# Finish stage of a two-block kernel: the rounding in whole tiles, the output product two steps back, rows loaded ahead of outputs

## The chip, the cores and the metric

The kernel runs on one core of one Trainium2 chip. That core has five engines that run side by side, each with its own queue of instructions: TensorE (PE in the profile, its weight loads PEld), VectorE (DVE), ScalarE (ACT), GpSimd (POOL) and SyncE (SP, which here only issues transfers). They wait for each other through semaphores. The metric is the device time of one execution in microseconds. Before the change three runs gave 1432.92, 1434.32 and 1435.97 us, median 1434.32.

## The reference, cut to what matters

Two transformer-like blocks act on 8 sequences of 1024 tokens with 128 features. The change touches the end of the second block only: the output of a gated delta-rule attention is normed per head and projected, and beside it a feed-forward layer with 352 hidden features runs whose inputs are rounded to a 4-bit grid in blocks of 16.

```python
GRID = [0, 0.5, 1, 1.5, 2, 3, 4, 6]
MID  = [0.25, 0.75, 1.25, 1.75, 2.5, 3.5, 5]

def fp4_quant_dequant(x):                 # blocks of 16 along the last dimension
    xb = x.reshape(..., 16)
    scale = max(max(|xb|) / 6, 1e-12)
    xn = xb / scale
    return GRID[searchsorted(MID, |xn|)] * sign(xn) * scale

# attention's end, o is [tokens, 4 heads, 32]
o = o * rsqrt(mean(o * o, axis=-1) + 1e-5) * rms_w
x_attn = o.reshape(tokens, 128) @ Wo

# feed-forward, xq and the weights already rounded
h = silu(xq @ w_gate.T) * (xq @ w_up.T)          # [tokens, 352]
x_ffn = fp4_quant_dequant(h) @ w_down_q.T
out = x + x_attn + x_ffn
```

## The kernel before, in words

The kernel is written out engine by engine. It runs in passes, with a barrier between them: set-up, turning the input, token mixing, experts, projections (`project_pass`), the delta rule over 32 chunks (`delta_pass`), and the finish (`finish_pass`). The change touches the last one, and the pieces of it that `delta_pass` already does for the first two tiles.

The finish works on 16 tiles of 512 tokens. A tile's hidden values are one array `hid_f` of 128 partitions by 4 x 352 = 1408 columns. For a tile t the work is a chain of stages:

- `load` (SP, L2255 and L2258): attention outputs into `o_in`, rounded rows into `x_in`. For the first two tiles `x_in` was loaded earlier.
- `up_proj` (PE, L2132) in two parts, for subtiles 0 and 1 and for 2 and 3: gate and up products into two banks each. `silu` (ACT, L2139 and L2141) empties the banks, also in two parts. `join` (DVE, L2155) multiplies both into `hid_f`.
- the rounding: `max_h`, `scale_h`, `invert_h`, `divide_h`, `negate_h` on DVE, then `size_h` on ACT (an Abs at L2147 and a Relu at L2149, into the single buffers `h_size` and `h_over`), then `add_h` (L2186), `subtract_h` (L2192) and `multiply_h` (L2199) on DVE. `divide_h`, `size_h`, `add_h`, `subtract_h` and `multiply_h` run in halves of 704 columns, so ScalarE can start on half 0 while VectorE divides half 1, and VectorE can add half 0 while ScalarE sizes half 1.
- the attention outputs: `square_o` (ACT, L2315), `sum_o` and `mean_o` (DVE, L2338 and L2344), `invert_o` (POOL, L2246), `divide_o` and `back_o` (DVE, L2352 and L2358).
- `turn_h` (PE, L2280) transposes the rounded tile into three banks, `copy_h` (ACT, L2322) copies them to `hT`, `project` (PE, L2290 to L2295) adds residual, attention and feed-forward products into `fin_f`, `finish` (ACT, L2327) copies that to `result`, `store` (SP, L2262) writes it out.

What sets the order is `sweep`. Each engine has a list of pairs (lag, stage); in step s it runs, in the order of the list, each stage for tile s - lag. The lists are the order in the program; each engine takes its instructions in this order. For steps 0 to 3 and after step 15 the steps are written out, between them a loop does two steps in a round. `not_begun` leaves a stage out for tiles 0 and 1, whose feed-forward up to the rounding is done inside `delta_pass` (`ffn_beside` on DVE, two calls of `size_h` on ACT).

In `finish_pass` before the change ACT's list squares the outputs of tile s-1, copies the turned tile s-2, empties the first up products of s, sizes s-1, finishes s-2, and empties the second up products of s. DVE's list has lag 1 throughout: in one step it joins a tile, norms its attention outputs and does its whole rounding.

Of the kernel before, what the change touches and what calls it, by code (L numbers as in the profile page):

```python
# [24 lines left out]
ALU = mybir.AluOpType  # L25
# [3 lines left out]
P = 128  # L29
# [1683 lines left out]
def delta_pass(nc, w, kept, ffn):  # L1713

    with ExitStack() as ctx:
# [54 lines left out]
        def _(block):  # L1770
# [120 lines left out]
            def _(act):  # L1891
# [20 lines left out]
                def step(k):  # L1912
                    if k + AHEAD < CHUNKS:
                        copy_gram(k + AHEAD)
                    act.wait_ge(mid_done, WARM + k + 1)
                    act.wait_ge(out_done, WARM + k)
                    act.activation(mid[:, :, :], ps_m[:, 0:B, :], ACT.Copy).then_inc(mid_ready, 1)
                    act.wait_ge(read_q, WARM + k + 1)
                    act.wait_ge(st_done, WARM + k + 1)
                    act.activation(ST[:, :, :], ps_st[:, 0:B, :], ACT.Copy).then_inc(st_ready, 1)  # L1920
                    if (k + 1) % CG:
                        copy_t(k + 1)
                    if k >= 2:
# [7 lines left out]
                    if k in (CHUNKS - 5, CHUNKS - 4):  # L1931
                        ffn.size_h(act, 0, 0, k - (CHUNKS - 5))

# [13 lines left out]
                for h in range(2):  # L1947
                    ffn.size_h(act, 1, 1, h)

            @block.vector  # L1950
            def _(dve):
# [51 lines left out]
                def ffn_beside(k):  # L2003
# [7 lines left out]
                    if k == CHUNKS - 6:  # L2011
                        ffn.divide_h(dve, 0, 0, 0)
                        ffn.divide_h(dve, 0, 0, 1)
                        ffn.negate_h(dve, 0, 0)
                    if k == CHUNKS - 4:
                        ffn.join(dve, 1, 1)
                        ffn.add_h(dve, 0, 0, 0)
                    if k == CHUNKS - 3:
                        ffn.add_h(dve, 0, 0, 1)
                        ffn.subtract_h(dve, 0, 0, 0)  # L2020
                        ffn.subtract_h(dve, 0, 0, 1)
                    if k == CHUNKS - 2:
                        ffn.multiply_h(dve, 0, 0, 0)
                        ffn.multiply_h(dve, 0, 0, 1)
                        ffn.max_h(dve, 1, 1)
                    if k == CHUNKS - 1:
                        ffn.scale_h(dve, 1, 1)
                        ffn.invert_h(dve, 1, 1)
                        ffn.divide_h(dve, 1, 1, 0)
                        ffn.divide_h(dve, 1, 1, 1)  # L2030
                        ffn.negate_h(dve, 1, 1)
                        ffn.add_h(dve, 1, 1, 0)
                        ffn.add_h(dve, 1, 1, 1)
                        ffn.subtract_h(dve, 1, 1, 0)
                        ffn.subtract_h(dve, 1, 1, 1)
                        ffn.multiply_h(dve, 1, 1, 0)
                        ffn.multiply_h(dve, 1, 1, 1)

# [47 lines left out]
class Ffn:  # L2086
# [25 lines left out]

    def half(self, a, h):
        return a[:, 2 * h:2 * h + 2, :]

    def flat(self, u):
        return self.hid[u][:, :, :].rearrange("p j f -> p (j f)")

    def grouped(self, u, h):
        return self.half(self.hid[u], h).rearrange("p j (g k) -> p j g k", k=FP4)  # L2120

    def spread(self, a, h):
        return a[:, :].rearrange("p (j g) -> p j g", j=SUBS)[:, 2 * h:2 * h + 2, :].unsqueeze(3)\
                      .to_broadcast([P, 2, self.NB, FP4])

# [16 lines left out]

    def size_h(self, act, t, u, h):
        act.wait_ge(self.h_scaled, 2 * t + h + 1)
        if not (isinstance(t, int) and t == 0):
            act.wait_ge(self.h_ready, 2 * (t - 1) + h + 1)
        act.activation(self.half(self.size, h), self.half(self.hid[u], h), ACT.Abs).then_inc(self.h_sized, 1)  # L2147
        act.wait_ge(self.h_sized, 2 * t + h + 1)
        act.activation(self.half(self.over, h), self.half(self.size, h), ACT.Relu, scale=FP4_SHIFT,  # L2149
                       bias=self.minus_c[:, 0:1]).then_inc(self.h_over, 1)  # L2150
# [7 lines left out]
    def max_h(self, dve, t, u):  # L2158
        dve.wait_ge(self.joined, t + 1)
        if not (isinstance(t, int) and t == 0):  # L2160
            dve.wait_ge(self.h_ready, 2 * t)
        dve.tensor_reduce(self.h_scale[:, :], self.flat(u).rearrange("p (g k) -> p g k", k=FP4), AX, ALU.max,
# [20 lines left out]
    def add_h(self, dve, t, u, h):  # L2183
        dve.wait_ge(self.h_over, 2 * t + h + 1)
        x = self.half(self.hid[u], h)
        dve.scalar_tensor_tensor(x, self.half(self.over, h), FP4_SHIFT * FP4_ONE, x, ALU.add, ALU.add)\  # L2186
           .then_inc(self.round_chain, 1)

    def subtract_h(self, dve, t, u, h):
        dve.wait_ge(self.round_chain, 4 * t + 1 + h)  # L2190
        x = self.half(self.hid[u], h)
        dve.scalar_tensor_tensor(x, self.half(self.over, h), FP4_SHIFT * FP4_ONE, x, ALU.add, ALU.subtract)\  # L2192
           .then_inc(self.round_chain, 1)

    def multiply_h(self, dve, t, u, h):
        dve.wait_ge(self.round_chain, 4 * t + 3 + h)
        dve.wait_ge(self.h_chain, 4 * t + 4)
        x = self.grouped(u, h)
        dve.tensor_tensor(x, x, self.spread(self.h_scale, h), ALU.mult).then_inc(self.h_ready, 1)  # L2199

# [9 lines left out]
def finish_pass(nc, w, kept, ffn, out):  # L2210

    with ExitStack() as ctx:
# [28 lines left out]
        def _(block):  # L2241
# [28 lines left out]
            def _(pe):  # L2270
# [13 lines left out]
                def project(t, u):  # L2284
# [4 lines left out]
                    for j in range(SUBS):  # L2289
# [4 lines left out]
                        for c, (at, n) in enumerate(FCH):  # L2294
# [3 lines left out]

                sweep(pe, TILES, [(2, turn_h), (0, not_begun(up_proj, (0, 1))), (2, project),
                                  (0, not_begun(up_proj, (2, 3)))])  # L2300

            @block.scalar
            def _(act):
# [3 lines left out]
                def size_h(t, u):  # L2307
                    for h in range(2):
                        ffn.size_h(act, t, u, h)

# [13 lines left out]
                def finish(t, u):  # L2324
# [4 lines left out]
                act.wait_ge(ffn.c_set, 1)  # L2329
                sweep(act, TILES, [(1, square_o), (2, copy_h), (0, not_begun(silu, (0, 1))),  # L2330
                                   (1, not_begun(size_h)), (2, finish), (0, not_begun(silu, (2, 3)))])

            @block.vector
            def _(dve):
# [52 lines left out]

                sweep(dve, TILES, [(1, not_begun(join)), (1, sum_o), (1, not_begun(max_h)), (1, mean_o),
                                   (1, not_begun(scale_h)), (1, not_begun(invert_h)), (1, not_begun(divide_h, 0)),
                                   (1, not_begun(divide_h, 1)), (1, not_begun(negate_h)), (1, divide_o), (1, back_o),  # L2390
                                   (1, not_begun(add_h, 0)), (1, not_begun(add_h, 1)), (1, not_begun(subtract_h, 0)),
                                   (1, not_begun(subtract_h, 1)), (1, not_begun(multiply_h, 0)),
                                   (1, not_begun(multiply_h, 1))])


# [21 lines left out]
```

## Time and profile before

| what | value |
|---|---|
| median of three runs | 1434.32 us (1432.92 to 1435.97) |
| profiled execution, own time | 1432.13 us |
| profiled execution, span of the trace | 1430.4 us |
| finish stage in the trace | 1210.06 to the end |
| busy over the whole span | PE 88%, PEld 70%, DVE 86%, ACT 63%, POOL 11% |
| mean granted TensorE clock | 0.958 of full speed |

The span runs from the first to the last instruction; the execution's own time is 1.7 us longer. Busy shares over the whole span mix passes with different limits, so the finish stage is read by itself: in a table of busy time by stretch, in the timeline, and in the groups of instructions by line and shape. In the timeline a row gives start, duration, engine, line, operation, output and input with their shapes, a count where equal neighbours are merged, and in brackets the idle time of the engine before it with what ended it.

### The profile page before, as it was taken

What the parts mean: (1) busy time and instruction counts of PE and PEld (TensorE: products, weight loads), DVE (VectorE), ACT (ScalarE), POOL (GpSimd) and SP (SyncE); (2) the same over time, 40 slices, a digit from 0 to 9 for tenths busy, and PEclk for the clock granted to TensorE, in tenths of its full rate; (3) what the DMA queues carried; (4) which work ended last, traced back from release to release, by engine and by line L of the source; (5) the groups of instructions that cost most, each with busy time, mean ns of one, the idle gap of its engine ahead of it and who ended that gap; (6) DMA issues with size and microseconds to landing.
All of it is one profiled execution on the core that took longest, in us unless ns stands there. A gap on an engine that the chain in (4) does not pass through costs nothing. (4 is left out here: it accounts for less than half of the span.)

```text
span 1430.4 us, 48558 instructions
## 1 busy us (share of the span) xinstructions
PE 1262.7 (88%) x18856; PEld 999.1 (70%) x18856; DVE 1235.3 (86%) x2664; ACT 902.3 (63%) x1665; POOL 153.1 (11%) x99
## 2 busy tenths in 40 slices
PE   5899979999999999999998799995688886788886
PEld 4676756777777777777776688874587775567665
DVE  6777539999999999999998699982999995599996
ACT  3575228877777777777776688873144324477674
POOL 3341000000000000000002132231000000222211
PEclk9899999999999999999999899997699998899999
DMA  9000013434433333433433145455267642111220
GB/s 248 19 1 1 7 33 103 119 125 123 121 120 119 119 121 120 119 119 121 122 121 82 57 143 169 141 182 157 82 218 217 193 151 87 59 57 53 66 66 23
DMA packets 148703, 153.94 MB, mean 108 GB/s; under 512 B 11712, under 2 KB 102176, under 8 KB 148640
## 3 DMA queue, kind: packets, MB, share of 16 engines
q1 hardware_dynamic: 141760, 148.10, 34.4%
q10 hardware_dynamic: 6880, 5.10, 1.1%
q8 instruction: 28, 0.46, 0.1%
q14 instruction: 35, 0.29, 0.1%
HBM read 114.88 MB, written 34.08 MB: 104 GB/s over the span
## 5 line engine op out<-in xcount | busy, mean ns | idle before, releaser
L1230 ACT ACTIVATE glu_a<-moe_a,b1s 128x512 f32<-128x512 f32 x256 | 176.2, 688 | 118.4 <-PE moe_a L1130 71.1
L1283 DVE TENSOR_TENSOR glu_a<-glu_a,gate_row 128x512 f32<-128x512 f32 x256 | 174.9, 683 | 0.1
L1307 DVE TENSOR_TENSOR a_lo<-glu_a,a_hi 128x512 fp32r<-128x512 f32 x192 | 131.2, 684 | 2.6 <-PE moe_y L1158 2.6
L1128 PE MATMUL moe_a<-x_hi,w_hi 128*128 128x512 f32 x256 | 129.2, 505 | 4.7 <-DVE w_lo L1292 4.7
L1206 ACT ACTIVATE a_hi<-glu_a 128x512 fp32r<-128x512 f32 x192 | 120.4, 627 | 3.5 <-DVE glu_a L1283 3.2
L1130 PE MATMUL moe_a<-x_hi,w_lo 128*128 128x512 f32 x256 | 100.5, 392 | 0.0
L1129 PE MATMUL moe_b<-x_lo,w_hi 128*128 128x512 f32 x256 | 100.2, 392 | 0.0
L1129 PE MATMUL moe_a<-x_lo,w_hi 128*128 128x512 f32 x256 | 100.2, 391 | 0.0
L1130 PE MATMUL moe_b<-x_hi,w_lo 128*128 128x512 f32 x256 | 100.1, 391 | 0.0
L1128 PE MATMUL moe_b<-x_hi,w_hi 128*128 128x512 f32 x256 | 100.0, 391 | 0.0
L1235 ACT ACTIVATE keyT<-moe_b,b1s 128x512 f32<-128x512 f32 x128 | 88.2, 689 | 0.6 <-PE moe_b L1130 0.6
L2246 POOL TENSOR_TENSOR o_inv<-o_m,minus_half 128x16 f32<-128x16 f32 x16 | 46.3, 2895 | 388.3 <-DVE o_m L2344 388.3
L1235 ACT ACTIVATE b_raw<-moe_b,b1s 128x512 f32<-128x512 f32 x128 | 87.8, 686 | 0.0
L1275 DVE SCALAR_TENSOR_TENSOR glu_a<-glu_a,keyT 128x512 f32<-128x512 f32 x128 | 87.5, 684 | 0.1
L1275 DVE SCALAR_TENSOR_TENSOR glu_a<-glu_a,b_raw 128x512 f32<-128x512 f32 x128 | 87.5, 683 | 0.0
L478 POOL TENSOR_TENSOR rs<-stats_var,minus_half 128x60 f32<-128x60 f32 (+1 forms) x2 | 11.0, 5504 | 656.3 <-DVE stats_var L470 656.3
L1156 PE MATMUL moe_y<-a_hi,w_hi 128*128 128x512 f32 x192 | 75.8, 395 | 5.0 <-DVE a_lo L1307 5.0
L1648 PE MATMUL prj<-nT_hi,conv_hi 128*128 128x512 f32 x192 | 78.7, 410 | 1.6 <-DVE nT_lo L1541 1.6
L1649 PE MATMUL prj<-nT_lo,conv_hi 128*128 128x512 f32 x192 | 77.3, 403 | 0.0
L1650 PE MATMUL prj<-nT_hi,conv_lo 128*128 128x512 f32 x192 | 77.0, 401 | 0.0
L1978 DVE TENSOR_TENSOR tinv<-tinv,solve_prod 128x60 f32<-128x60 f32 (+15 forms) x248 | 75.1, 339 | 1.3
L1128 PEld LDWEIGHTS moe_a<-x_hi,w_hi 128*128 128x128 f32 x256 | 48.3, 189 | 39.4 <-issue 16.7
(299 smaller groups left out, 3298.3 us busy)
## 6 DMA issues: line engine op xcount, KB each, us to landing
gate_row<-gate_scratch SPq DMA_DIRECT2D x256, 256.0 KB, 3.2
kqg_in<-kq_scratch SPq DMA_DIRECT2D x32, 256.0 KB, 2.9
kq_in<-kq_scratch SPq DMA_DIRECT2D x32, 256.0 KB, 2.6
acc<-in_L_attn_inputs SPq DMA_DIRECT2D x8, 512.0 KB, 6.7
kq_scratch<-q_out SPq DMA_DIRECT2D x16, 256.0 KB, 2.3
xq_scratch<-qT SPq DMA_DIRECT2D x16, 256.0 KB, 2.1
v_scratch<-v_rows SPq DMA_DIRECT2D x16, 256.0 KB, 2.4
k_scratch<-k_out SPq DMA_DIRECT2D x16, 256.0 KB, 2.8
```

Source lines behind the costliest of these rows:

```text
L1128: pe.matmul(bank[:, :], w1_hi[:, e, s, :], hi, start=True, stop=False)
L1129: pe.matmul(bank[:, :], w1_hi[:, e, s, :], lo, start=False, stop=False)
L1130: return pe.matmul(bank[:, :], w1_lo[:, e, s, :], hi, start=False, stop=True)
L1206: act.activation(a_hi[i % 3][:, :], glu_a[e % 4][:, :], ACT.Copy).then_inc(a_hi_ready, 1)
L1230: act.activation(glu_a[e % 4][:, :], ps_a[u][:, :], ACT.Gelu_apprx_sigmoid, bias=w["b1"][:, 0, e:e + 1]).then_inc(a_glu, 1)
L1235: act.activation(b_raw[u][:, :], ps_b[u][:, :], ACT.Identity, bias=w["b1"][:, 1, e:e + 1])\
L1275: dve.scalar_tensor_tensor(a, a, GLU_LIMIT, b_raw[u][:, :], ALU.min, ALU.mult)\
L1283: dve.tensor_tensor(a, a, gate_row[e % 4][:, :], ALU.mult).then_inc(weighted, 1)
L1307: dve.tensor_tensor(a_lo[i % 2][:, :], glu_a[e % 4][:, :], a_hi[i % 3][:, :], ALU.subtract)\
L1648: pe.matmul(by_batch(bank), hi, nT_hi[u][:, :, shifted], start=start, stop=False)
L1649: pe.matmul(by_batch(bank), hi, nT_lo[u][:, :, shifted], start=False, stop=False)
L1650: return pe.matmul(by_batch(bank), lo, nT_hi[u][:, :, shifted], start=False, stop=stop)
```

## The change

The halves go: `divide_h`, `size_h`, `add_h`, `subtract_h`, `multiply_h` each become one operation of 1408 columns, and their semaphores count tiles instead of halves. The lists of `finish_pass` are put in another order:

- DVE: `divide_o` and `back_o` move from lag 1 to lag 2 and to the front of the step; `add_h`, `subtract_h`, `multiply_h` move from lag 1 to lag 2, behind `join`; max to negate come last.
- ACT: `square_o` moves from lag 1 at the front to lag 0 behind the second `silu`; `size_h` comes last; `finish` comes straight after `copy_h` and ahead of the second `silu`.
- PE: the first `up_proj` comes ahead of `turn_h`.
- SP: in `load` the rows `x_in` are requested ahead of the outputs `o_in`.

In `delta_pass` the two halves of `size_h` for tile 0, one after chunk 27 and one after chunk 28, become one call after chunk 27, and the whole `add_h` waits until chunk 29.

The core of the diff (the new forms of `add_h`, `subtract_h`, `multiply_h` follow that of `divide_h`):

```diff
-    def size_h(self, act, t, u, h):
-        act.wait_ge(self.h_scaled, 2 * t + h + 1)
+    def size_h(self, act, t, u):
+        act.wait_ge(self.h_scaled, t + 1)
         if not (isinstance(t, int) and t == 0):
-            act.wait_ge(self.h_ready, 2 * (t - 1) + h + 1)
-        act.activation(self.half(self.size, h), self.half(self.hid[u], h), ACT.Abs).then_inc(self.h_sized, 1)
+            act.wait_ge(self.h_ready, t)
+        act.activation(self.size[:, :, :], self.hid[u][:, :, :], ACT.Abs).then_inc(self.h_sized, 1)
...
-    def divide_h(self, dve, t, u, h):
+    def divide_h(self, dve, t, u):
         dve.wait_ge(self.h_chain, 4 * t + 3)
-        x = self.grouped(u, h)
-        dve.tensor_tensor(x, x, self.spread(self.h_inv, h), ALU.mult).then_inc(self.h_scaled, 1)
+        x = self.grouped(u)
+        dve.tensor_tensor(x, x, self.spread(self.h_inv), ALU.mult).then_inc(self.h_scaled, 1)
...
                 def load(t, u):
                     cols = bass.ds(TILE * t, TILE)
-                    wait_free(sp, divided, t, 1)
-                    sp.dma_start(by_chunk(o_in[u][:, :]), chunks_of(kept["o"], t, u)).then_inc(o_loaded[u], 16)
                     if not (isinstance(t, int) and t < BEGUN):
                         wait_free(sp, ffn.up, t, SUBS)
                         sp.dma_start(ffn.x_in[u][:, :], kept["xq"][:, cols]).then_inc(ffn.x_loaded[u], 16)
+                    wait_free(sp, divided, t, 1)
+                    sp.dma_start(by_chunk(o_in[u][:, :]), chunks_of(kept["o"], t, u)).then_inc(o_loaded[u], 16)
...
-                sweep(pe, TILES, [(2, turn_h), (0, not_begun(up_proj, (0, 1))), (2, project),
+                sweep(pe, TILES, [(0, not_begun(up_proj, (0, 1))), (2, turn_h), (2, project),
                                   (0, not_begun(up_proj, (2, 3)))])
...
-                sweep(act, TILES, [(1, square_o), (2, copy_h), (0, not_begun(silu, (0, 1))),
-                                   (1, not_begun(size_h)), (2, finish), (0, not_begun(silu, (2, 3)))])
+                sweep(act, TILES, [(0, not_begun(silu, (0, 1))), (2, copy_h), (2, finish),
+                                   (0, not_begun(silu, (2, 3))), (0, square_o), (1, not_begun(size_h))])
...
-                sweep(dve, TILES, [(1, not_begun(join)), (1, sum_o), (1, not_begun(max_h)), (1, mean_o),
...
+                sweep(dve, TILES, [(2, divide_o), (2, back_o), (1, sum_o), (1, mean_o), (1, not_begun(join)),
+                                   (2, not_begun(add_h)), (2, not_begun(subtract_h)), (2, not_begun(multiply_h)),
...
```

How the instructions stand on three engines, before and after. Line numbers of the changed file differ; the names are the same.

On ScalarE, step 3 of the finish stage, before: `o_sq` and the sizing belong to tile 2, `hT` and `result` to tile 1, `gated` and `lifted` to tile 3.

```order
L2315 ACTIVATE o_sq<-o_in 128x512
L2322 ACTIVATE hT<-fin_h 128x512 x2
L2322 ACTIVATE hT<-fin_h 96x512
L2139 ACTIVATE gated<-fin_g 128x352
L2141 ACTIVATE lifted<-fin_u 128x352
...
L2147 ACTIVATE h_size<-hid_f 128x704
L2149 ACTIVATE h_over<-h_size,minus_c 128x704
...
L2327 ACTIVATE result<-fin_f 128x512
L2139 ACTIVATE gated<-fin_g 128x352
L2141 ACTIVATE lifted<-fin_u 128x352
```

The same step on ScalarE in the changed kernel; `o_sq` now belongs to tile 3.

```order
L2126 ACTIVATE gated<-fin_g 128x352
L2128 ACTIVATE lifted<-fin_u 128x352
...
L2308 ACTIVATE hT<-fin_h 128x512 x2
L2308 ACTIVATE hT<-fin_h 96x512
L2313 ACTIVATE result<-fin_f 128x512
L2126 ACTIVATE gated<-fin_g 128x352
L2128 ACTIVATE lifted<-fin_u 128x352
...
L2301 ACTIVATE o_sq<-o_in 128x512
L2134 ACTIVATE h_size<-hid_f 128x1408
L2136 ACTIVATE h_over<-h_size,minus_c 128x1408
```

The sizing has moved from ahead of `result` to the end of the step, behind `result`, the second pair of up products and the square.

On VectorE, the first step after the loop, before; every row belongs to tile 15.

```order
L2155 TENSOR_TENSOR hid_f<-gated,lifted 128x1408
L2338 TENSOR_REDUCE o_m<-o_sq 128x16
L2162 TENSOR_REDUCE h_scale<-hid_f 128x88
...
L2181 TENSOR_TENSOR hid_f<-hid_f,h_inv 128x704 x2
L2176 TENSOR_SCALAR h_scale<-h_scale 128x88
L2352 TENSOR_TENSOR o_rows<-o_in,o_inv 128x512
L2358 STREAM_TRANSPOSE oN<-o_rows 128x512
L2186 SCALAR_TENSOR_TENSOR hid_f<-h_over,hid_f 128x704 x2
L2192 SCALAR_TENSOR_TENSOR hid_f<-h_over,hid_f 128x704 x2
L2199 TENSOR_TENSOR hid_f<-hid_f,h_scale 128x704 x2
```

The same step on VectorE in the changed kernel: the rows of `o_rows`, `oN` and of lines 2173, 2179 and 2186 belong to tile 14, the others to tile 15.

```order
L2338 TENSOR_TENSOR o_rows<-o_in,o_inv 128x512
L2344 STREAM_TRANSPOSE oN<-o_rows 128x512
L2324 TENSOR_REDUCE o_m<-o_sq 128x16
L2330 SCALAR_TENSOR_TENSOR o_m<-q_norm,o_m 128x16
L2142 TENSOR_TENSOR hid_f<-gated,lifted 128x1408
L2173 SCALAR_TENSOR_TENSOR hid_f<-h_over,hid_f 128x1408
L2179 SCALAR_TENSOR_TENSOR hid_f<-h_over,hid_f 128x1408
L2186 TENSOR_TENSOR hid_f<-hid_f,h_scale 128x1408
L2149 TENSOR_REDUCE h_scale<-hid_f 128x88
...
L2168 TENSOR_TENSOR hid_f<-hid_f,h_inv 128x1408
L2163 TENSOR_SCALAR h_scale<-h_scale 128x88
```

The last three operations of the rounding now stand between a tile's join and its own maximum, and the product and transpose of the outputs stand first.

On SyncE, the first transfers of the finish stage, before.

```order
L2255 DMA o_in<-o_scratch 128x4x128 x3
L2258 DMA x_in<-xq_scratch 128x512
L2262 DMA out<-result 128x4x128
L2255 DMA o_in<-o_scratch 128x4x128
L2258 DMA x_in<-xq_scratch 128x512
```

The same on SyncE in the changed kernel.

```order
L2245 DMA o_in<-o_scratch 128x4x128 x2
L2243 DMA x_in<-xq_scratch 128x512
L2245 DMA o_in<-o_scratch 128x4x128
L2249 DMA out<-result 128x4x128
L2243 DMA x_in<-xq_scratch 128x512
```

The first row load has moved ahead of the third output load, and every later one ahead of its step's output load.

## Rows read from the trace of the kernel before

**Rows 1.** Busy time by stretch: us, PE, PEld, DVE, ACT, POOL busy (instructions), TensorE clock, DMA

```profile
1234.56:1405.71 171.15, 145.22 (x879) 115.86 (x877) 164.83 (x222) 123.28 (x222) 37.62 (x13) 0.97 0.19 59
```

**Rows 2.** Timeline, VectorE: multiply_h of tile 2 and of tile 15

```profile
1246.00 1.69 DVE L2199 TENSOR_TENSOR hid_f<-hid_f,h_scale 128x704 f32<-128x704 f32 x2
...
1417.13 1.69 DVE L2199 TENSOR_TENSOR hid_f<-hid_f,h_scale 128x704 f32<-128x704 f32 x2
```

**Rows 3.** Timeline, the last tile from its turn to its result

```profile
1418.87 2.82 PE L2280 MATMUL fin_h<-ident,hid_f 128*128 128x128 f32 x12 [5.97 <-DVE hid_f L2199]
...
1421.73 0.59 ACT L2322 ACTIVATE hT<-fin_h 96x512 f32<-96x512 f32 x1 [0.26 <-PE fin_h L2280]
1422.42 0.46 PE L2290 MATMUL fin_f<-acc,ident 128*128 128x128 f32 x2 [0.73 <-issue]
...
1427.16 0.60 ACT L2327 ACTIVATE result<-fin_f 128x512 f32<-128x512 f32 x1 [4.84 <-PE fin_f L2295]
```

**Rows 4.** Timeline, a result to the next square; a turn and its copies at full clock

```profile
1231.60 0.60 ACT L2327 ACTIVATE result<-fin_f 128x512 f32<-128x512 f32 x1 [4.10 <-PE fin_f L2295]
...
1234.33 0.62 ACT L2315 ACTIVATE o_sq<-o_in 128x512 f32<-128x512 f32 x1
...
1247.82 1.52 PE L2280 MATMUL fin_h<-ident,hid_f 128*128 128x128 f32 x12 [2.07 <-DVE hid_f L2199]
1248.50 1.56 ACT L2322 ACTIVATE hT<-fin_h 128x512 f32<-128x512 f32 x3 [1.74 <-PE fin_h L2280]
```

**Rows 5.** Groups by line and shape: count, busy us, mean ns, idle before

```profile
L2149 ACT ACTIVATE h_over<-h_size,minus_c 128x704 f32<-128x704 f32 x32 | 28.2, 882 | 1.0
L2147 ACT ACTIVATE h_size<-hid_f 128x704 f32<-128x704 f32 x32 | 25.0, 782 | 12.3 <-DVE hid_f L2181 11.4 <-ACT o_buf L1926 0.9
L2315 ACT ACTIVATE o_sq<-o_in 128x512 f32<-128x512 f32 x16 | 10.0, 625 | 8.5 <-DMA o_in<-o_scratch 7.3 <-DVE o_m L2338 0.8
L1895 ACT ACTIVATE tinv<-eye 128x1024 f32<-128x1024 f32 x8 | 8.3, 1052 | 5.1 <-POOL eye L1831 5.1
L2155 DVE TENSOR_TENSOR hid_f<-gated,lifted 128x1408 f32<-128x1408 f32 x16 | 25.9, 1619 | 10.4 <-ACT lifted L2141 10.4
L2338 DVE TENSOR_REDUCE o_m<-o_sq 128x16 f32<-128x512 f32 x16 | 10.8, 677 | 3.8 <-ACT o_sq L2315 3.8
```

**Rows 6.** Timeline, the sizing inside the delta pass and its last multiply

```profile
1184.96 0.38 ACT L1917 ACTIVATE mid<-dl_m 128x256 f32<-128x256 f32 x1 [0.58 <-PE dl_m L1859]
...
1202.36 0.79 ACT L2147 ACTIVATE h_size<-hid_f 128x704 f32<-128x704 f32 x1 [0.47 <-ACT o_buf L1926]
...
1208.10 1.69 DVE L2199 TENSOR_TENSOR hid_f<-hid_f,h_scale 128x704 f32<-128x704 f32 x2
```

**Rows 7.** Timeline, the start of the finish stage: loads and first products

```profile
1210.06 8.55 SPq L2255 DMA_DIRECT2D o_in<-o_scratch  x3
...
1218.65 0.50 SPq L2258 DMA_DIRECT2D x_in<-xq_scratch  x1
...
1221.94 1.54 PE L2132 MATMUL fin_g<-wgu,x_in 128*128 128x352 f32 x2 [9.04 <-DMA x_in<-xq_scratch]
...
1226.79 0.53 PE L2290 MATMUL fin_f<-acc,ident 128*128 128x128 f32 x2
...
1233.20 0.58 SPq L2258 DMA_DIRECT2D x_in<-xq_scratch  x1
...
1236.28 0.86 PE L2132 MATMUL fin_g<-wgu,x_in 128*128 128x352 f32 x2 [1.04 <-DMA x_in<-xq_scratch]
```

**Rows 8.** Busy time by stretch, columns as in rows 1: clock around idle TensorE

```profile
1248.00:1250.00 2.00, 2.00 (x15) 1.75 (x15) 2.00 (x3) 1.50 (x4) 0.00 (x0) 1.00 0.00 1
1258.50:1260.80 2.30, 0.04 (x1) 0.00 (x0) 2.30 (x4) 0.98 (x2) 0.00 (x0) 1.00 0.91 276
1261.00:1263.00 2.00, 2.00 (x12) 1.94 (x12) 2.00 (x3) 1.03 (x2) 0.00 (x0) 0.55 0.07 25
1418.87:1421.00 2.13, 2.13 (x10) 2.10 (x11) 0.00 (x0) 0.72 (x2) 0.00 (x0) 0.50 0.00 0
```

More of the change, by code:

```diff
@@ L1946, in _ @@
                     step(k)
-                for h in range(2):
-                    ffn.size_h(act, 1, 1, h)
+                ffn.size_h(act, 1, 1)
             @block.vector
@@ L2028, in ffn_beside @@
                         ffn.invert_h(dve, 1, 1)
[L2029 to L2030 removed]
+                        ffn.divide_h(dve, 1, 1)
                         ffn.negate_h(dve, 1, 1)
[L2032 to L2037, printed above, removed]
+                        ffn.add_h(dve, 1, 1)
+                        ffn.subtract_h(dve, 1, 1)
+                        ffn.multiply_h(dve, 1, 1)
                 def scan(g):
@@ L2111, in __init__, with grouped, spread @@
         self.h_chain, self.h_ready, self.round_chain = sem("h_chain"), sem("h_ready"), sem("h_round_chain")
-    def half(self, a, h):
-        return a[:, 2 * h:2 * h + 2, :]
     def flat(self, u):
         return self.hid[u][:, :, :].rearrange("p j f -> p (j f)")
[L2119 to L2124, printed above, removed]
+    def grouped(self, u):
+        return self.flat(u).rearrange("p (g k) -> p g k", k=FP4)
+    def spread(self, a):
+        return a[:, :].unsqueeze(2).to_broadcast([P, SUBS * self.NB, FP4])
     def up_proj(self, pe, t, u, subtiles, banks):
@@ L2141, in silu @@
             act.activation(self.lifted[u][:, j, :], banks[1][j % 2][:, 0:FFN], ACT.Copy).then_inc(self.up_copied, 1)
-    def size_h(self, act, t, u, h):
-        act.wait_ge(self.h_scaled, 2 * t + h + 1)
+    def size_h(self, act, t, u):
+        act.wait_ge(self.h_scaled, t + 1)
         if not (isinstance(t, int) and t == 0):
-            act.wait_ge(self.h_ready, 2 * (t - 1) + h + 1)
-        act.activation(self.half(self.size, h), self.half(self.hid[u], h), ACT.Abs).then_inc(self.h_sized, 1)
-        act.wait_ge(self.h_sized, 2 * t + h + 1)
-        act.activation(self.half(self.over, h), self.half(self.size, h), ACT.Relu, scale=FP4_SHIFT,
+            act.wait_ge(self.h_ready, t)
+        act.activation(self.size[:, :, :], self.hid[u][:, :, :], ACT.Abs).then_inc(self.h_sized, 1)
+        act.wait_ge(self.h_sized, t + 1)
+        act.activation(self.over[:, :, :], self.size[:, :, :], ACT.Relu, scale=FP4_SHIFT,
                        bias=self.minus_c[:, 0:1]).then_inc(self.h_over, 1)
@@ L2176, in negate_h, with add_h, subtract_h, multiply_h @@
         dve.tensor_scalar(self.h_scale[:, :], self.h_scale[:, :], -1.0, None, ALU.mult).then_inc(self.h_chain, 1)
-    def divide_h(self, dve, t, u, h):
+    def divide_h(self, dve, t, u):
         dve.wait_ge(self.h_chain, 4 * t + 3)
-        x = self.grouped(u, h)
-        dve.tensor_tensor(x, x, self.spread(self.h_inv, h), ALU.mult).then_inc(self.h_scaled, 1)
[L2183 to L2186, printed above, removed]
+        x = self.grouped(u)
+        dve.tensor_tensor(x, x, self.spread(self.h_inv), ALU.mult).then_inc(self.h_scaled, 1)
+    def add_h(self, dve, t, u):
+        dve.wait_ge(self.h_over, t + 1)
+        x = self.hid[u][:, :, :]
+        dve.scalar_tensor_tensor(x, self.over[:, :, :], FP4_SHIFT * FP4_ONE, x, ALU.add, ALU.add)\
            .then_inc(self.round_chain, 1)
[L2189 to L2192, printed above, removed]
+    def subtract_h(self, dve, t, u):
+        dve.wait_ge(self.round_chain, 2 * t + 1)
+        x = self.hid[u][:, :, :]
+        dve.scalar_tensor_tensor(x, self.over[:, :, :], FP4_SHIFT * FP4_ONE, x, ALU.add, ALU.subtract)\
            .then_inc(self.round_chain, 1)
-    def multiply_h(self, dve, t, u, h):
-        dve.wait_ge(self.round_chain, 4 * t + 3 + h)
+    def multiply_h(self, dve, t, u):
+        dve.wait_ge(self.round_chain, 2 * t + 2)
         dve.wait_ge(self.h_chain, 4 * t + 4)
-        x = self.grouped(u, h)
-        dve.tensor_tensor(x, x, self.spread(self.h_scale, h), ALU.mult).then_inc(self.h_ready, 1)
+        x = self.grouped(u)
+        dve.tensor_tensor(x, x, self.spread(self.h_scale), ALU.mult).then_inc(self.h_ready, 1)
 def not_begun(stage, *parts):
@@ L2307, in size_h @@
                 def size_h(t, u):
-                    for h in range(2):
-                        ffn.size_h(act, t, u, h)
+                    ffn.size_h(act, t, u)
                 def square_o(t, u):
```

43 lines of the change are left out of this document (18 added, 25 removed).

## The prediction

> **What bounds the kernel now.** I read four views, in this order. First the busy time of the finish stage's steady part: VectorE is busy 164.83 of 171.15 us, TensorE 145.22, ScalarE 123.28 [rows 1]. So VectorE sets the pace, and what the others wait for costs nothing there. Second the timeline of VectorE: tile 2's last multiply ends at 1246.00 + 1.69 = 1247.69, tile 15's at 1417.13 + 1.69 = 1418.82 [rows 2]; that is 171.13 us for 13 tiles, 13.16 us a tile, of which 164.83 / 13 = 12.68 are busy. Third the timeline of the last tile from that multiply to its result, since there nothing else is in the way: turn, copies, product and result follow one another alone [rows 3]. Fourth the groups by line and shape, for what an operation costs by its width [rows 5]. What the reader is to see: each engine alone has room in a tile's 13.16 us, but the stages of one tile from the multiply to the result are 8 us long in a row, and it is the order of the lists that decides whether the next tile's stages lie beside them or behind them.
>
> **What the change ties together.** On ScalarE the sizing of tile t+1 now stands behind the copies of tile t, its result, the second up products of tile t+2 and a square. The copies wait for the turn, the turn for tile t's multiply. And tile t+1's add, subtract and multiply wait for its sizing. So from the multiply of one tile to that of the next there is now one closed ring: turn, copies, product, result, silu pairs, square, Abs and Relu, add, subtract, multiply. Before, the sizing stood ahead of the result and its input came from VectorE's own step, so no such ring ran through a whole product. The ring's length is worked out from rows:
>
> - Multiply to result. In the last tile from 1418.82 to the start of the result at 1427.16: 8.34 us [rows 2, 3]. In that stretch the turn took 2.82 us at a granted clock of 0.50, 1.2 GHz, after TensorE had been idle for 5.97 us [rows 3, 8]. At the full clock, 2.4 GHz, a turn took 1.52 us, and from the multiply's end at 1247.69 to the copies' end at 1250.06 it was 2.37 us instead of 3.50 [rows 2 to 4, 8]. So the same piece is 7.21 us at full clock.
> - Result to the end of the square: 1231.60 to 1234.95, 3.35 us [rows 4]; there the four silu operations run at the pace of the second up products, as they will in the ring.
> - Abs and Relu whole. No row has 1408 columns on ScalarE. From 512 to 1024 columns an operation grows from 0.625 to 1.052 us, 0.83 ns a column; 704 columns more make 0.78 into 1.37 and 0.88 into 1.47, together 2.84 [rows 5]. At most it is two halves each, 3.33. I take 2.87, near the slope.
> - Add, subtract, multiply whole: VectorE's row of 1408 columns is 1.62 [rows 5], three make 4.86; a pair of halves is 1.69 [rows 2], three make 5.07. Each waits for the one before, so I take 4.95.
>
> The sum is 8.34 + 3.35 + 2.87 + 4.95 = 19.51 us with the turn at half clock, 18.38 at full clock, against 13.16 now.
>
> **Which clock.** In the ring TensorE is done with the second up products about 2.4 us after the result starts; the first up products of the tile after next wait for their row load, which is requested behind the store, at most 1.6 us after the result starts, and lands 3.1 later [rows 4, 7]: 13.0 us after the multiply. They take 2.4 us at full clock (half of the 4.85 from 1221.94 to 1226.79, which ran at half clock [rows 7]). Then TensorE is idle from about 15.4 to 19.5, some 4 us. After 2.07 us idle the clock stayed at 1.00, after 2.30 it fell to 0.55 in the next stretch, after 5.97 it was 0.50 [rows 3, 4, 8]. Four lie past the second, so I take half clock at the turn. The Trainium skill (TensorE: Matmul & The Clock Gate, "Why this matters for your kernels") warns that idle gaps between bursts of matmuls put the array back at half its clock; the trace agrees (0.50 after 5.97 us). By that rule the ring is 19.51, without it 18.38.
>
> **What lies beside the ring.** VectorE's other work: a step is at most 12.68 us, less the three operations; after the multiply come maximum to negate, then outputs' product and transpose of the tile, which needs no wait since POOL's root is a step old. Then the sum waits for the square, 11.69 us after the multiply, and sum, mean and join (0.68, about 0.2, 1.62 [rows 5]) end at 14.2, just ahead of the sizing at 14.56. If that cover fails it costs 0.3 us a tile. The first silu pairs follow the sizing and end before 18.5 even with the up products at half clock; the row load has that same room. The output load follows the row load on SP and has a whole step.
>
> **The other parts.** In the delta pass the whole sizing of tile 0 is 2.87 instead of one half, 1.70 (0.78 + 0.88 and a wait); ScalarE had 0.58 idle behind it before `mid` [rows 6], so the chunk chain loses about 0.6. At the pass's end sizing to multiply was 1202.36 to 1209.79, 7.43; now 2.87 + 4.95 = 7.82: 0.4 more. Together +1.0.
>
> At the start of the finish the first row load leaves after two output loads, at about 1211.3 instead of 1218.65, and lands 3.3 later [rows 7]. But the first up products, 4.85 at half clock, now stand ahead of the turn on TensorE: 1214.6, 1219.4, copies 1221.7, result at 1226.6 (4.84 from copies to result [rows 3]). Second row load 1228.2, landed 1231.3, up products to 1233.7, turn and copies 1236.0, result 1240.8, square 1244.2, sizing 1247.1, multiply of tile 2 at 1252.0: 4.3 later than now. The early row load wins 7 us and the new order eats it.
>
> **The sum.** Twelve rings of 19.51 in place of 13.16: +76.2. The thirteenth has no second up products and no square, since tile 16 doesn't exist: result (0.60) in place of 3.35, so 16.76, +3.6. From the last multiply to the end nothing changes. With +1.0 and +4.3: +85.1. The profiled execution took 1432.13 us itself for a span of 1430.4, so 1517.2; the median of the runs shown lies 2.2 above that execution, so 1519.
>
> **Rivals.**
> - *The clock holds.* TensorE's burst of up products in the middle keeps it at 2.4 GHz over the turn. For it: 2.07 us idle left it up [rows 4, 8]. Against: 4 us are longer than the 2.30 after which it fell. Ring 18.38: 12 x 5.22 + 2.5 + 5.3 = +70.4, time 1505.
> - *The ring is longer yet.* The half clock lasts into the product (at the start of the stage it lasted through 4.85 us of products [rows 7]), the sizing is nearer 3.33, VectorE's three nearer 5.07. With 0.6 for the clock the ring is 20.7, 13 x 1.2 more: 1535.
> - *VectorE stays the bound, and the kernel gets faster.* Then a tile is VectorE's own step. Four pairs of 1.69 become 1.62 [rows 2, 5], 0.28 a tile, and the waits for POOL and ScalarE, at most 13.16 - 12.68 = 0.48, can go too: between 3.6 and 9.9 us in 13 tiles. Taking 7, and 1.0 lost in the delta pass, 1428. The Trainium skill (Perfetto Trace Analysis, "Optimizing Scalar/DVE Operations") says that larger operations help an engine that is saturated, and VectorE at 96% is; it also says that smaller ones let others start sooner where an engine's waits make bubbles elsewhere. By the first sentence the time is this 1428. It decides only where the ring is below 13.16, so ScalarE would have to reach the sizing 6.3 us sooner than its list lets it. Nothing in its new list lets it do so: the result that it copies needs the product, and the product the turn.
> - *Nothing measurable changes.* That needs the ring to come out at 13.2; only a far smaller product would give it.
>
> **How the numbers follow.** Forecast, ring at 19.5: 0.60. Clock holds: 0.20. Longer ring: 0.14. VectorE's bound: 0.06, of which 0.02 would lie within 0.2% of before, about what a measurement of this kernel can tell from no change. So slower 0.94, same 0.02, faster 0.04. The range runs from a little below the case of the held clock to a little above that of the longer ring: 1500 to 1537.
>
> **What would show it.** In the changed profile: ends of the whole multiply 19.5 us apart (18.4 if the clock holds); VectorE's busy share in the steady part near 12.5 / 19.5, two thirds, and its add waiting some microseconds for ScalarE's Relu; ScalarE idle before `hT` for the turn and before the result for the product; the turn at 2.8 us behind 4 us of idle TensorE; tile 2's multiply near 1253. The prediction is wrong if VectorE stays above 90% busy there, or if multiplies lie 13 us apart.

## The result, and the profile after

The changed kernel takes 1531.19 us, median of 4 runs (1528.67 to 1532.35), against 1434.80 for the kernel before, measured side by side: ratio 1.0671, 95% interval 1.0654 to 1.0688. The forecast was 1519, with a range from 1500 to 1537. The profiled execution took 1532.14 us for a span of 1530.0, at a mean clock of 0.926 in place of 0.958.

Busy time from the start of tile 2's multiply to that of tile 14's, after, with the columns of [rows 1]:

```profile
1251.01:1498.41 247.40, 170.50 (x808) 132.25 (x808) 155.56 (x156) 108.23 (x176) 36.07 (x12) 0.81 0.13 36
```

These are 12 steps of one tile: 247.40 / 12 = 20.62 us each. VectorE has about as much work a tile as before (155.56 / 12 = 12.96 us, where it was 12.68) but is busy for only 155.56 / 247.40 = 63% of the time, where it was 96% [rows 1]. No engine is full now: TensorE comes first with 170.50 / 247.40 = 69%. What waits for what is in the waits of the finish stage from 1250 to 1515 us, after; the columns are us in total, times, longest:

```profile
DVE o_m L2324 <- ACT o_sq L2301: 83.5, 12, 8.3
...
ACT result L2313 <- PE fin_f L2282: 78.7, 13, 7.3
ACT hT L2308 <- PE fin_h L2267: 52.4, 38, 6.2
...
PE fin_h L2267 <- DVE hid_f L2186: 42.3, 13, 8.8
PE fin_g L2119 <- DMA x_in<-xq_scratch: 27.8, 11, 2.9
```

VectorE waits for ScalarE (its sum for the square), ScalarE for TensorE (the copies for the turn, the result for the product), TensorE for VectorE (the turn for the multiply). That is the closed ring, read straight from three lines. Two rings that follow one another, in the timeline of after:

```profile
1334.94 1.62 DVE L2186 TENSOR_TENSOR hid_f<-hid_f,h_scale 128x1408 f32<-128x1408 f32 x1
1336.71 2.82 PE L2267 MATMUL fin_h<-ident,hid_f 128*128 128x128 f32 x12 [3.51 <-DVE hid_f L2186]
1340.34 0.48 PE L2277 MATMUL fin_f<-acc,ident 128*128 x2 [0.81 <-ACT hT L2308]
1345.22 0.60 ACT L2313 ACTIVATE result<-fin_f 128x512 f32<-128x512 f32 x1 [5.07 <-PE fin_f L2282]
1347.83 0.62 ACT L2301 ACTIVATE o_sq<-o_in 128x512 f32<-128x512 f32 x1
1348.35 1.37 ACT L2134 ACTIVATE h_size<-hid_f 128x1408 f32<-128x1408 f32 x1
1348.49 0.69 DVE L2324 TENSOR_REDUCE o_m<-o_sq 128x16 f32<-128x512 f32 x1 [6.09 <-ACT o_sq L2301]
1349.60 1.67 DVE L2142 TENSOR_TENSOR hid_f<-gated,lifted 128x1408 f32<-128x1408 f32 x1
1349.75 1.47 ACT L2136 ACTIVATE h_over<-h_size,minus_c 128x1408 f32<-128x1408 f32 x1
1349.96 1.53 PE L2119 MATMUL fin_g<-wgu,x_in 128*128 128x352 f32 x2 [2.53 <-DMA x_in<-xq_scratch]
1351.25 1.62 DVE L2173 SCALAR_TENSOR_TENSOR hid_f<-h_over,hid_f 128x1408 f32<-128x1408 f32 x1
...
1354.66 1.62 DVE L2186 TENSOR_TENSOR hid_f<-hid_f,h_scale 128x1408 f32<-128x1408 f32 x1
1356.34 2.69 PE L2267 MATMUL fin_h<-ident,hid_f 128*128 128x128 f32 x12 [2.20 <-DVE hid_f L2186]
1359.85 0.79 PE L2277 MATMUL fin_f<-acc,ident 128*128 x2 [0.82 <-ACT hT L2308]
1366.38 0.60 ACT L2313 ACTIVATE result<-fin_f 128x512 f32<-128x512 f32 x1 [6.73 <-PE fin_f L2282]
1371.17 0.85 PE L2119 MATMUL fin_g<-wgu,x_in 128*128 128x352 f32 x2 [2.57 <-DMA x_in<-xq_scratch]
1375.83 1.63 DVE L2186 TENSOR_TENSOR hid_f<-hid_f,h_scale 128x1408 f32<-128x1408 f32 x1
```

The first ring is 1354.66 - 1334.94 = 19.72 us, the second 21.17, and from the fourth on they alternate to the end. Their pieces, beside the terms of the forecast:

| piece of the ring | forecast | short ring | long ring |
|---|---|---|---|
| multiply's end to result's start | 8.34 | 1345.22 - 1336.56 = 8.66 | 1366.38 - 1356.28 = 10.10 |
| result to square's end | 3.35 | 1348.45 - 1345.22 = 3.23 | the three together |
| square's end to add's start | 2.87 | 1351.25 - 1348.45 = 2.80 | 1377.46 - 1366.38 |
| add to multiply's end | 4.95 | 1356.28 - 1351.25 = 5.03 | = 11.08 |
| ring | 19.51 | 19.72 | 21.18 |

Only the first piece differs. The busy time by stretch of after shows why; the two stretches are the products of the two rings, and the third number from the right is the clock:

```profile
1340.34:1345.22 4.88, 4.88 (x42) 4.77 (x43) 2.02 (x4) 0.00 (x1) 0.00 (x0) 1.00 0.00 0
...
1359.85:1366.38 6.53, 6.53 (x42) 6.42 (x43) 2.23 (x4) 0.00 (x0) 0.00 (x0) 0.73 0.00 0
```

The turn runs at half clock in both (2.82 and 2.69 us; 1.52 at full clock [rows 4]). In the long ring the half clock lasts on into the product, 6.53 us in place of 4.88. Both stretches hold 42 matmul rows.

After the last multiply, in the timeline of after, against [rows 3]:

```profile
1515.10 1.62 DVE L2186 TENSOR_TENSOR hid_f<-hid_f,h_scale 128x1408 f32<-128x1408 f32 x1
...
1520.33 0.76 PE L2277 MATMUL fin_f<-acc,ident 128*128 128x128 f32 x2 [0.73 <-issue]
...
1526.71 0.60 ACT L2313 ACTIVATE result<-fin_f 128x512 f32<-128x512 f32 x1 [6.48 <-PE fin_f L2282]
```

From the multiply's end at 1516.72 to the result it is 9.99 us now and was 8.34: the first product matmuls take 0.76 where they took 0.46 [rows 3].

### The profile page after: what moved, and what is told of

Read it like the earlier page. It is cut to its first block and busy times, and to the rows that moved or that the text cites. A ratio compares the mean times of both kernels' runs of the same rounds, so it can differ in the third digit from the quotient of the medians.

```text
span 1530.0 us, 48419 instructions
## 1 busy us (share of the span) xinstructions
PE 1304.5 (85%) x18856; PEld 1027.9 (67%) x18856; DVE 1238.4 (81%) x2600; ACT 897.6 (59%) x1633; POOL 155.5 (10%) x99
## 5 line engine op out<-in xcount | busy, mean ns | idle before, releaser
L2119 PE MATMUL fin_g<-wgu,x_in 128*128 128x352 f32 x112 | 52.9, 560 | 45.8 <-DMA x_in<-xq_scratch 45.8
L2324 DVE TENSOR_REDUCE o_m<-o_sq 128x16 f32<-128x512 f32 x16 | 10.9, 683 | 98.3 <-ACT o_sq L2301 98.3
L2267 PE MATMUL fin_h<-ident,hid_f 128*128 128x128 f32 (+1 forms) x192 | 40.7, 394 | 50.7 <-DVE hid_f L2186 50.7
```

The lines of the kernel that those rows point to most:

```text
L2119: pe.matmul(banks[a][j % 2][:, 0:FFN], self.x_in[u][:, P * j:P * j + P], self.w["wgu"][:, a, :], start=True, stop=True).then_inc(done, 1)
L2267: mm = pe.transpose(ps_h[c][0:n, P * j:P * j + P], hid[u][:, j, at:at + n], w["ident"][:, :])
```

## The experiments

The first four, and the one on the load order, are the changed kernel with the edit shown. In the diffs a list is shortened: `silu01` stands for `(not_begun(silu, (0, 1)))`, `up_proj 0,1` for `not_begun(up_proj, (0, 1))` and so on; the other entries are left out where `...` stands.

**Sizing ahead of the result (e1_size_early).**

```diff
-sweep(act, ..., [(0, silu01), (2, copy_h), (2, finish), (0, silu23), (0, square_o), (1, size_h)])
+sweep(act, ..., [(0, silu01), (2, copy_h), (1, size_h), (2, finish), (0, silu23), (0, square_o)])
```

> The changed kernel with one edit: ScalarE's sizing stands straight behind the copies, ahead of the result. Theory (two arms close the ring behind the square: the sizing on ScalarE, and sum, mean and join on VectorE, 2.80 us each): the join's arm is left as long, so the ring stays at about 20.6 us and the time within 3 us of the changed kernel's 1531. Rival (the sizing's place alone is the cost): the ring loses the 2.8 us of the sizing, 13 times, 1495 or less.

Measured: 1523.60 us, 1.0621 [1.0603, 1.0638]. In the timeline of this kernel:

```profile
1360.72 1.47 ACT L2136 ACTIVATE h_over<-h_size,minus_c 128x1408 f32<-128x1408 f32 x1
...
1368.28 0.69 DVE L2324 TENSOR_REDUCE o_m<-o_sq 128x16 f32<-128x512 f32 x1 [7.45 <-ACT o_sq L2301]
1369.38 1.68 DVE L2142 TENSOR_TENSOR hid_f<-gated,lifted 128x1408 f32<-128x1408 f32 x1
1370.98 1.61 DVE L2173 SCALAR_TENSOR_TENSOR hid_f<-h_over,hid_f 128x1408 f32<-128x1408 f32 x1
```

The Relu is done at 1362.19, nearly 9 us before the add, and still the add starts at 1370.98, at once behind the join, whose sum waited for the square. The rings stay at 21.1 and 19.6. So the sizing alone doesn't hold the ring: VectorE's own list holds the add behind the square just as long. The time lies 7.6 us below the changed kernel's, where at most 3 were expected. Between the two traces it is 9.5 (1530.0 to 1520.5), and most of that is the end of the stage: the last ring is 12.26 in place of 16.69, as tile 16 has no square and so the second arm is missing there, and from the last multiply to the result it is 7.15 in place of 9.99, as this turn and its product ran at full clock (the turn 1.53 us; copies to result 4.84, where it was 6.48). The expectation had left out the end.

**Add, subtract, multiply ahead of the sum (e2_join_late).**

```diff
-[(2, divide_o), (2, back_o), (1, sum_o), (1, mean_o), (1, join), (2, add_h), (2, subtract_h), (2, multiply_h), ...]
+[(2, divide_o), (2, back_o), (2, add_h), (2, subtract_h), (2, multiply_h), (1, sum_o), (1, mean_o), (1, join), ...]
```

> The changed kernel with one edit: on VectorE sum, mean and join stand behind the multiply instead of ahead of the add. Theory of two arms: the sizing's arm is left, the ring stays at about 20.6 us, time within 3 us of 1531. Rival (VectorE's new order alone is the cost): the ring loses 2.8 us, 1495 or less.

Measured: 1533.81 us, 1.0683 [1.0662, 1.0705], rings 21.2 and 19.7 as in the changed kernel. The other arm alone holds it too.

**Both edits (e3_both).** The diff is the two above together.

> Both edits together: sizing ahead of the result, and sum, mean and join behind the multiply. Theory of two arms: no ring runs through the product any more; VectorE's step of about 13.2 us plus some 1.3 us of wait for the sizing, 14.5 us a tile, 1450 to 1460. Rival (two edits that each do nothing do nothing together): 1531.

Measured: 1456.44 us, 1.0157 [1.0139, 1.0175], rings of 14.97. Two arms of nearly equal length close the ring, and only cutting both opens it: 1.0621 and 1.0683 alone, 1.0157 together. What is left is a smaller wait, in the waits and the timeline of this kernel:

```profile
DVE hid_f L2173 <- ACT h_over L2136: 18.8, 13, 1.5
...
1367.53 1.67 DVE L2142 TENSOR_TENSOR hid_f<-gated,lifted 128x1408 f32<-128x1408 f32 x1
1369.23 1.62 DVE L2149 TENSOR_REDUCE h_scale<-hid_f 128x88 f32<-128x1408 f32 x1
```

**More work for TensorE (e4_warm).** 36 transposes of the identity per tile, whose output nobody reads, 12 before and 24 behind the first up products.

```diff
-sweep(pe, TILES, [(0, up_proj 0,1), (2, turn_h), (2, project), (0, up_proj 2,3)])
+sweep(pe, TILES, [(0, warm(12)), (0, up_proj 0,1), (0, warm(24)), (2, turn_h), (2, project), (0, up_proj 2,3)])
```

> The changed kernel with 36 extra transposes of a constant per tile on TensorE, 12 ahead of and 24 behind the first up products, into a bank that is free there; their results are overwritten. They fill idle time, so the clock should hold. Theory (the 1.1 us a ring above the forecast, and 1.1 of the forecast itself, are half clock in the turn and in the product): ring 18.6 us, time about 1505. Rival (the excess is waits of another kind, as the register steps of the loop): 1531 or, as the extra transposes delay the turn, more.

Measured: 1510.78 us, 1.0528 [1.0511, 1.0546]. In the timeline of this kernel:

```profile
1369.29 1.63 DVE L2186 TENSOR_TENSOR hid_f<-hid_f,h_scale 128x1408 f32<-128x1408 f32 x1
1371.05 1.52 PE L2267 MATMUL fin_h<-ident,hid_f 128*128 128x128 f32 x12 [1.18 <-DVE hid_f L2186]
...
1378.37 0.60 ACT L2320 ACTIVATE result<-fin_f 128x512 f32<-128x512 f32 x1 [5.07 <-PE fin_f L2282]
...
1387.81 1.63 DVE L2186 TENSOR_TENSOR hid_f<-hid_f,h_scale 128x1408 f32<-128x1408 f32 x1
```

The turn takes 1.52 us, behind 1.18 us of idle time where it was 2.20 and 3.51, and the ring is 1387.81 - 1369.29 = 18.52, against 18.38 in the forecast's case of a clock that holds. So the half clock costs 20.62 - 18.5 = 2.1 us a ring. The time missed the expectation by 6 us at the two ends of the stage. Tile 2's multiply starts at 1257.16, 6.15 later; 1.34 of that was there before the stage began (the delta pass's last multiply starts at 1210.90 in place of 1209.56), and in the rest the transposes stand in the way. The last ring is 19.42 in place of 16.69. The Trainium skill (TensorE: Matmul & The Clock Gate, "Why this matters for your kernels") warns of idle gaps between bursts of matmuls; these two runs agree: turns of 2.7 to 2.8 us with the gaps, 1.52 with the gaps filled.

**The wholes alone (e5_whole_only).** The kernel before, its lists and its load order, with the rounding in wholes of 1408 columns, in the delta pass too.

```diff
-for h in range(2):
-    ffn.size_h(act, t, u, h)
+ffn.size_h(act, t, u)
```

and the same for divide, add, subtract and multiply.

> The kernel before with whole operations of 1408 columns and their semaphores, but all lists and loads in the old order. Theory (the order closes the ring, the widths do not): a VectorE step of 13.16 less 0.28 for four merged pairs plus about 1.0 of wait, since the add now waits for a whole sizing of 2.87 behind 1.9 us of other work: 13.9 us a tile, with the delta pass's 1.4 about 1446. Rival (the halves are what kept the stages apart): most of the loss shows here, 1500 or more.

Measured: 1451.09 us, 1.0112 [1.0096, 1.0129]; the multiplies start 14.27 us apart, twice 15.3. In the waits and the timeline of this kernel:

```profile
DVE hid_f L2173 <- ACT h_over L2136: 15.8, 13, 2.1
...
1348.10 1.62 DVE L2173 SCALAR_TENSOR_TENSOR hid_f<-h_over,hid_f 128x1408 f32<-128x1408 f32 x1 [1.06 <-ACT h_over L2136]
```

The add must now wait for the whole Abs and the whole Relu. With halves the first add could start behind the first half. So in the old order the wholes cost some 16 us, 5 more than expected: 14.27 us a tile where 13.9 were.

**The lists alone (e7_lists_only).** The kernel before, its halves, with the new lists of all engines and the new load order.

> The kernel before with its halves of 704 columns, but with the changed kernel's lists and load order. Theory: the ring is there with halves too, since the join's arm has the same length: within 5 us of the changed kernel's 1531. Rival (with halves the sizing overlaps the add and opens the ring): 1435 to 1460.

Measured: 1527.00 us, 1.0640 [1.0624, 1.0656]. In its waits the sum stands behind the square as in the changed kernel:

```profile
DVE o_m L2338 <- ACT o_sq L2315: 81.8, 12, 8.6
```

So the lists make the loss, whatever the width. The changed kernel lies 4 us above; the two were not timed side by side and their intervals touch, so that the wholes add to the loss in this order is not shown.

**The load order undone (e8_outputs_first).**

```diff
+                    wait_free(sp, divided, t, 1)
+                    sp.dma_start(by_chunk(o_in[u][:, :]), ...)
                     if not (isinstance(t, int) and t < BEGUN):
                         wait_free(sp, ffn.up, t, SUBS)
                         sp.dma_start(ffn.x_in[u][:, :], ...)
-                    wait_free(sp, divided, t, 1)
-                    sp.dma_start(by_chunk(o_in[u][:, :]), ...)
```

> The changed kernel with only the load order undone: outputs ahead of rows. Theory: the first rows leave some 7 us later, the first product and with it everything later by up to 7, 1538; in the rings the rows come 0.6 us later and that is hidden. Rival (the rows' arrival sits in the ring, as TensorE waits over 2 us for them in each): 0.6 more in each of 12 rings, 1545.

Measured: 1532.59 us (1528.78 to 1536.49), 1.0671 [1.0645, 1.0697]: no change that these runs can tell, where some 7 us more were expected. The first products and the first multiplies, in the timeline of this kernel:

```profile
1223.51 1.54 PE L2119 MATMUL fin_g<-wgu,x_in 128*128 128x352 f32 x2 [21.01 <-DMA x_in<-xq_scratch]
...
1259.54 1.62 DVE L2186 TENSOR_TENSOR hid_f<-hid_f,h_scale 128x1408 f32<-128x1408 f32 x1
1278.07 1.62 DVE L2186 TENSOR_TENSOR hid_f<-hid_f,h_scale 128x1408 f32<-128x1408 f32 x1
```

and the first products in that of the changed kernel:

```profile
1216.30 1.54 PE L2119 MATMUL fin_g<-wgu,x_in 128*128 128x352 f32 x2 [13.92 <-DMA x_in<-xq_scratch]
```

The early row load is worth 7.2 us at the first products, and tile 2's multiply starts 1259.54 - 1251.01 = 8.5 us later without it. But the next ring is then 18.53 us in place of 21.87, since its turn and product run at full clock, and at the last multiply 5.6 are left (1520.70 to 1515.10). In the median it is 1.4, with two runs near 1529 and two near 1536. Why executions keep a different part of the 8.5 is left open: only one of them has a trace.

**The products first (e6_products_first).** The changed kernel, but a step's up products and silu all ahead of the turn and the copies, the sizing ahead of the result, the store a step later.

```diff
-sweep(sp, TILES, [(0, load), (2, store)])
+sweep(sp, TILES, [(0, load), (3, store)])
-sweep(pe, ..., [(0, up_proj 0,1), (2, turn_h), (2, project), (0, up_proj 2,3)])
+sweep(pe, ..., [(0, up_proj 0,1), (0, up_proj 2,3), (2, turn_h), (2, project)])
-sweep(act, ..., [(0, silu01), (2, copy_h), (2, finish), (0, silu23), (0, square_o), (1, size_h)])
+sweep(act, ..., [(0, silu01), (0, silu23), (0, square_o), (2, copy_h), (1, size_h), (2, finish)])
```

> The changed kernel's VectorE list and whole operations, with another order elsewhere: TensorE does both up products, then turn, then product; ScalarE both silu pairs and the square, then copies, sizing, result; SP stores one step later, so that loads don't wait for a result. Theory: both arms (sizing, and square to join) now lie beside the product instead of behind it, VectorE's 12.4 to 13 us of work is the step again: 1424 to 1434. Rival (a new ring through TensorE's products or ScalarE): 1445 or more.

Measured: 1432.27 us (11 runs, 1430.81 to 1433.45), 0.9980 [0.9971, 0.9989]. The square and the silu no longer stand behind the product, so neither arm passes through it any more; the sizing still waits for the copies, but not for the result. VectorE's wait at the sum is gone from the steady part, and its busy time from tile 2's multiply to 1402 us shows the bound back where it was, 148.81 / 156.74 = 95%:

```profile
1245.26:1402.00 156.74, 129.64 (x811) 103.28 (x809) 148.81 (x154) 107.76 (x178) 32.00 (x12) 1.00 0.20 57
```

**The same with halves (e9_halves_first).** The lists of the last experiment with the kernel before's halves of 704 columns.

> The last list order that came out at 1432.3 us, but with the rounding in halves of 704 columns as in the kernel before, in the finish stage and at the end of the delta pass. It asks what the wholes themselves are worth once the lists no longer form the ring. Theory: VectorE is the bound there, and then halves only cost it their fixed part: four pairs of 1.69 in place of four wholes of 1.62 make 0.28 us a tile, 13 tiles 3.6 us; the delta pass gives back about 1. So 1433 to 1437 us, multiplies 13.4 to 13.8 apart. Rival: the halves let Abs start on the first half while VectorE still divides the second, and that is worth more than the fixed part; then it comes out below 1432, at 1426 to 1430, with multiplies 13.0 to 13.2 apart.

Measured: 1429.43 us (9 runs, 1427.77 to 1433.87), 0.9964 [0.9952, 0.9975]. The rival came out on the time, though not by its distance between multiplies, which is 13.37 to 13.47 (the wholes: 13.43 to 13.53). VectorE's three rounding operations and the maximum behind them, first of the wholes (e6_products_first):

```profile
1334.60 1.67 DVE L2142 TENSOR_TENSOR hid_f<-gated,lifted 128x1408 f32<-128x1408 f32 x1
1336.19 1.61 DVE L2173 SCALAR_TENSOR_TENSOR hid_f<-h_over,hid_f 128x1408 f32<-128x1408 f32 x1
1337.84 1.63 DVE L2179 SCALAR_TENSOR_TENSOR hid_f<-h_over,hid_f 128x1408 f32<-128x1408 f32 x1
1339.59 1.62 DVE L2186 TENSOR_TENSOR hid_f<-hid_f,h_scale 128x1408 f32<-128x1408 f32 x1
1341.32 1.62 DVE L2149 TENSOR_REDUCE h_scale<-hid_f 128x88 f32<-128x1408 f32 x1
```

then of the halves (e9_halves_first), where a row is a pair:

```profile
1334.56 1.68 DVE L2186 SCALAR_TENSOR_TENSOR hid_f<-h_over,hid_f 128x704 f32<-128x704 f32 x2
1336.16 1.68 DVE L2192 SCALAR_TENSOR_TENSOR hid_f<-h_over,hid_f 128x704 f32<-128x704 f32 x2
1337.77 1.68 DVE L2199 TENSOR_TENSOR hid_f<-hid_f,h_scale 128x704 f32<-128x704 f32 x2
1339.56 1.62 DVE L2162 TENSOR_REDUCE h_scale<-hid_f 128x88 f32<-128x1408 f32 x1
```

From the start of the add to that of the maximum the wholes take 5.13 us and the halves 5.00, though a pair's duration is longer. Most of the 3.1 us between the two spans (1430.8 and 1427.7) lies outside the steady part: tile 2's multiply starts 1.4 earlier with halves (1243.87) and the last tile's step is 1.15 shorter (11.10 to 12.25), while the 12 steps between give 0.65. The two were not timed side by side and their intervals overlap; what is shown is that wholes win nothing here. The Trainium skill (Perfetto Trace Analysis, "Optimizing Scalar/DVE Operations") says that larger operations can help a saturated engine. On VectorE at 95% they didn't (5.13 us against 5.00), and the measurement decides.

## Why the prediction came out as it did

- *The ring.* Right, and shown: the rows above follow the named order, and e3_both and e6_products_first open it. But it has two arms of nearly equal length at the add. The forecast named the one through the sizing and had the other as a cover: the sum, mean and join were to end at 14.2 us after the multiply, just ahead of the sizing at 14.56. They end at 1351.27 - 1336.56 = 14.71, the sizing at 14.66. That is a tie; it cost nothing in time, but it moved the wait: VectorE stands at the sum for the square, not at the add for the Relu as forecast, and e1_size_early showed that the arm through the join holds the ring by itself. So what the forecast asked for before VectorE could be the bound, that ScalarE reach the sizing 6.3 us sooner, would not have been enough: there Relu ends nearly 9 us ahead of the add and the ring stays.
- *Multiply to result, 8.34 us: the term that was mis-sized.* It measured 8.66 in the short ring above and 10.10 in the long one. The row it came from [rows 3] has the half clock end with the turn; in the long ring it lasts into the product. Of the twelve rings the five short ones are together 1.0 us over the forecast, the seven long ones 12.3. This was the first reason of the rival "the ring is longer yet", priced at 20.7 a ring and 1535; the mean ring was 20.62, so the measured time lies 4 us below that rival and 12 above the likeliest case. Its other two reasons did next to nothing: the three operations took 5.03 in place of 4.95, and the sizing's piece was shorter than forecast, 2.80 in place of 2.87.
- *From the last multiply to the end nothing changes.* Missed by the same term, the half clock in the product: 9.99 in place of 8.34.
- *Half clock at the turn.* Right in its effect: 2.69 to 2.82 us, and the opposite case is e4_warm. The idle time before it was put at 4 us and is 2.20 and 3.51: the up products of the ring before end later, in the short ring they start at 1349.96 and take 4.17 us, most of it at half clock. The forecast's reason was that four lie past the 2.30 us after which the clock had fallen [rows 8]. Behind 2.20 that reason isn't there, and the half clock came all the same, so for this turn the step was right by luck.
- *The smaller terms.* Delta pass: the second multiply ends at 1211.18 in place of 1209.79, +1.4 (forecast +1.0); 0.6 of it was there ahead of the sizing (the `mid` before it at 1180.41 in place of 1179.79), so the change made 0.8. From there to the end of tile 2's multiply it is 41.45 in place of 37.90, +3.55 (forecast +4.3). The two misses nearly cancel: that multiply ends at 1252.63 (near 1253). Last ring 16.69 (16.76). VectorE busy 63% (two thirds).
- *The sum.* 12 rings 247.40 - 234.1 = +13.3, the tail +1.65, tile 2 -0.4, the last ring -0.1: 14.5 us, which is the difference between the span of 1530.0 and the 1515.5 that the forecast implied (1430.4 + 85.1).
- *Larger operations as a gain of 0.28 us a tile, in the rival of VectorE's bound.* Wrong, though nothing of the forecast rested on it. Durations of a pair overlap the next row, so 1.69 against 1.62 was no difference in pace; from start to start the halves are the faster.

## What to carry to other kernels

When a list moves a stage behind another engine's wait, follow every path from an instruction back to itself one step later, through all the in-order queues, and add it up: if that ring is longer than the busiest engine's step, the ring is the time, and every arm of it has to be cut. Put what needs nothing from this step's chain (the next tile's products, its square) ahead of the instructions that wait for it. Price an operation from start to start behind its true neighbour, and take a ring's matmuls at both clocks, with both ends in the sum.

## What the runs showed of the hardware

- The clock of a periodic stage need not be periodic with it: with the same instructions each time, rings of 19.72 and 21.17 us alternate. The first up products run at half clock in one (1.53 us a pair) and nearly not in the next (0.85), the product's start the other way round (0.48 and 0.79). Both turns are at half clock, behind 3.51 and 2.20 us of idle time. The idle time just ahead of a turn doesn't decide it alone. Two turns that follow one another, each with the up products ahead of it, in the timeline of e8_outputs_first:

```profile
1257.82 1.38 PE L2119 MATMUL fin_u<-wgu,x_in 128*128 128x352 f32 x2
1261.30 1.53 PE L2267 MATMUL fin_h<-ident,hid_f 128*128 128x128 f32 x12 [2.10 <-DVE hid_f L2186]
...
1277.58 1.38 PE L2119 MATMUL fin_u<-wgu,x_in 128*128 128x352 f32 x2
1279.74 2.82 PE L2267 MATMUL fin_h<-ident,hid_f 128*128 128x128 f32 x12 [0.79 <-DVE hid_f L2186]
```

The first turn is at full clock behind 2.10 us of idle time, the second at half clock behind 0.79. Ahead of both, the last up products ran at half clock (1.38 us a pair; 0.76 at full clock), so the clock of the burst just before doesn't decide alone either: ahead of the first turn it rose again while TensorE was idle. Why it rises sooner in one ring than in the next is left open.

- On VectorE a 128x1408 operation was followed after 1.59 us by one that doesn't wait for it (the join of 1334.60 in e6_products_first) and after 1.70 by one that does (the join of 1367.53 in e3_both, with the maximum behind it). Pairs of halves, where a half waits for the operation two places ahead, follow each other after 1.60 and 1.61, from add to multiply, where wholes take 1.65 and 1.75.
- ScalarE's Abs and Relu of 1408 columns take 1.37 and 1.47 us, which is what the slope from 512 to 1024 columns gave [rows 5].
